# Two of the queries' five scalings on ScalarE, more warming matmuls, and a new order string

## What was changed

ScalarE scales tiles 0 and 1 of the queries' x, GpSimd the other three; a semaphore of its own tells TensorE of ScalarE's part. The waves after the step `beta` go from 1 to 3, and 7 are added after the first weight's turn. ORDER is replaced.

```diff
+QUERIES_ON_ACT = (0, 1)
-WAVES_AFTER = {("beta",): 1, ("xturn", 0, 1): 3}
+WAVES_AFTER = {("beta",): 3, ("wturn", "wk"): 7, ("xturn", 0, 1): 3}
 ORDER = (
-    "lklllkkqkqkllllqqkqqkkkkklvkkkkkkqqqqqkklvqqqkklkkkkkkvkllkkkmevkkkkkkvmkekkkkkkkkmekkkkkkvkmmekkkmk",
+    "kklkqkqllqqkkqqlllllllkkkkvkkkkqqqkkqkkkkqqqqkkvkklkkkkvlkvkkemkkkklkvkekmkkkkkekkkmkkkkkkvkmmekkkkk",
...
 # GpSimd
-                        tiles = [(P if i < QT else RS, KB + i, xqp[:, i]) for i in range(QT + 1)]
+                        tiles = [(P if i < QT else RS, KB + i, xqp[:, i]) for i in range(QT + 1) if i not in QUERIES_ON_ACT]
...
 # ScalarE
+                elif step == ("scale", "q"):
+                    act.wait_ge(xqp_loaded, 16)
+                    act.wait_ge(rstd_ready, number["rstd", "q"] + 1)
+                    for i in QUERIES_ON_ACT:
+                        last = nc.scalar.activation(xqp[:, i], xqp[:, i], ACT.Identity, scale=rstd[:, KB + i:KB + i + 1])
+                    last.then_inc(queries_scaled, 1)
...
 # TensorE, xturn
                         pe.wait_ge(scaled, number["scale", which] + 1)
+                        if which == "q":
+                            pe.wait_ge(queries_scaled, 1)
...
 # TensorE, after xturn_mini and after project
+                    waves(WAVES_AFTER.get(step, 0))
```

More of the change, by code:

```diff
@@ L212 @@
 ORDER = (
-    "lklllkkqkqkllllqqkqqkkkkklvkkkkkkqqqqqkklvqqqkklkkkkkkvkllkkkmevkkkkkkvmkekkkkkkkkmekkkkkkvkmmekkkmk",
[L214 to L219, removed]
+    "kklkqkqllqqkkqqlllllllkkkkvkkkkqqqkkqkkkkqqqqkkvkklkkkkvlkvkkemkkkklkvkekmkkkkkekkkmkkkkkkvkmmekkkkk",
+    "kmmmeekkkkkkkmmmkmsekesmvvvmsmsmvmsppmsemvessvmmmsmvvmvmepkmspkevsevmmmmpsmppsmsmspsmmpkmspppmsmpeff",
+    "svmvspmvmmvvmmpmvmpvmvmvvmmvmmvvvmvmmmevvvfmmmmmvvfsmsmmsffespmsmpsmmspmssvmspsmspsmspsmspsmspsmspms",
+    "spvmssvmmmesespmsmpsefspsmsvmmsvfvmseppsmpmsmpsspmsfmpffmsfmsmfsmfsmspmsmpmfsfmsespffsemfsmmspsmspse",
+    "spsmspsmspsesmspsmspsmpmsmpsmspmmspmsspmsspmsmpmsdpssfpmspsfmspmsdmmdssdsffpsmsppsmfsdsfdsppdsspdsps",
+    "spdspsdspmsfsspmspsdsmpdspssmmmpmfsspmsspmsmsspdspmmpsmspsmsfsmpmsfdsmsfpdsmppmmsspsmsfsmspfssdppfmm",
+    "psssfppmffspffmssfffsppfsfsffssppffffspfsffppfffffffffffffff",
 )
@@ L418, in attention_mix @@
         scaled = sem("scaled")
+        queries_scaled = sem("queries_scaled")
         xT_ready = sem("xT_ready")
```

## The program it belongs to

```python
x = L0_attn_x                                   # (1, 4096, 256), 16 heads of 16
x = x + attention(layernorm(x), wq, wk, wv) @ wo.T      # causal softmax
x = x + ffn(layernorm(x), W_r, W_k, W_v, mu_r, mu_k)    # RWKV channel mix
# ffn: xr, xk = mixes of x and of x one token back
#      sigmoid(xr @ W_r) * (square(relu(xk @ W_k)) @ W_v)
```

## Baseline

| | before |
|---|---|
| median of 3 runs | 322.54 us |
| the profiled execution | 321.08 us, span 319.0 us |
| spans of the cores | 317.0 to 319.0 us |
| granted clock, mean | 0.998 to 1.000 |
| PE busy | 296.7 us (93%) |
| DVE busy | 246.0 us (77%) |
| ACT busy | 214.4 us (67%) |
| POOL busy | 72.9 us (23%) |
| chain that ended last | PE 59%, DVE 23%, issue 7%, ACT 6% |

### One profiled run, no edit

One profiled execution on the slowest core, in us unless ns is written; L12 is line 12 of the kernel. 1 busy time (PEld: TensorE's weight loads), 2 busy tenths in 40 slices (PEclk: granted clock), 3 DMA queues, 4 the chain that ended last, 5 costly groups with the idle time before them and its releaser, 6 DMA issues.

```text
span 319.0 us, 12204 instructions; the slowest of 8 cores (317.0 to 319.0 us)
## 1 busy us (share of the span) xinstructions
PE 296.7 (93%) x5208; PEld 178.7 (56%) x5208; DVE 246.0 (77%) x525; ACT 214.4 (67%) x309; POOL 72.9 (23%) x190
## 2 busy tenths in 40 slices
PE   8979999999989998999899999899999998989985
PEld 8745445466655664444564444434554466667773
DVE  4886999989999999975899977779886457553342
ACT  1345435366564226699878799887999988987823
POOL 5299978122111010002100021001200221120110
PEclk9999999999999999999999999999999999999999
DMA  6937853501015000000000100000000000000100
GB/s 153 301 124 231 309 197 110 205 12 39 2 70 152 2 2 3 2 2 5 4 2 2 34 3 2 4 2 2 6 2 3 2 4 7 22 4 8 31 18 16
DMA packets 9592, 16.72 MB, mean 52 GB/s; under 512 B 1572, under 2 KB 4628, under 8 KB 9508
## 3 DMA queue, kind: packets, MB, share of 16 engines
q1 hardware_dynamic: 9236, 15.80, 15.4%
q0 software_dynamic: 160, 0.08, 0.2%
q10 hardware_dynamic: 144, 0.07, 0.1%
HBM read 8.20 MB, written 0.53 MB: 27 GB/s over the span
## 4 chain that ended last, share of the span: by engine, by line
PE 59%; DVE 23%; issue 7%; ACT 6%; DMA 2%; POOL 2%; POOLq 0%; SPq 0%; DVEq 0%; ACTq 0%
DVE row_max L929 19%; PE ctx_ps L1221 17%; PE banks L1056 11%; PE banks L1119 9%; PE banks L1158 9%; PE banks L1139 5%; ACT probs L790 3%; PE banks L1265 3%; DMA values<-core_x 2%; PE banks L1102 1%; PE banks L1284 1%; ACT shared L790 1%; DVE bn L847 1%; PE banks L1171 1%; DVE shared L990 1%
## 5 line engine op out<-in xcount | busy, mean ns | idle before, releaser
L929 DVE TENSOR_REDUCE row_max<-banks 128x1 f32<-128x512 f32 x288 | 179.4, 682 | 33.5 <-PE banks L1158 23.6
L790 ACT ACTIVATE probs<-banks,pow_out 128x1008 f32<-128x1008 f32 (+3 forms) x118 | 115.5, 1026 | 17.5 <-PE banks L1056 16.0
L1056 PE MATMUL banks<-queries,keys 64*64 64x126 f16 (+3 forms) x1856 | 62.2, 238 | 5.3 <-ACT probs L790 1.6
L1158 PE MATMUL banks<-keys,queries 64*64 64x512 f16 (+3 forms) x704 | 58.8, 357 | 5.9 <-DVE row_max L929 3.4
L1221 PE MATMUL ctx_ps<-probs,values 128*32 128x126 f32 (+3 forms) x1304 | 58.5, 308 | 0.8 <-issue 0.7
L1056 PEld LDWEIGHTS banks<-queries,keys 64*64 64x64 f16 x1856 | 34.7, 106 | 37.3 <-ACT probs L790 12.5
L790 ACT ACTIVATE shared<-banks,pow_out 128x1008 f32<-128x1008 f32 (+2 forms) x46 | 47.4, 1063 | 8.0 <-PE banks L1056 7.8
L1221 PEld LDWEIGHTS ctx_ps<-probs,values 128*32 128x32 f32 x1304 | 32.0, 109 | 17.0 <-issue 10.4
L1158 PEld LDWEIGHTS banks<-keys,queries 64*64 64x64 f16 x704 | 19.9, 104 | 31.6 <-DVE row_max L929 12.9
L1139 PE MATMUL banks<-wvT,shared 128*128 128x256 f32 x128 | 34.5, 398 | 0.2 <-DVE row_max L929 0.2
L714 POOL TENSOR_SCALAR_AFFINE_SELECT probs<-probs 62x126 f32<-62x126 f32 x44 | 12.9, 293 | 87.0 <-ACT probs L790 87.0
(11 more groups left out here) (129 smaller groups left out, 260.9 us busy)
## 6 DMA issues: line engine op xcount, KB each, us to landing
keys<-halves SPq DMA_DIRECT2D x24, 256.0 KB, 2.5
values<-core_x SPq DMA_DIRECT2D x8, 512.0 KB, 6.5
shared<-core_xqp SPq DMA_DIRECT2D x1, 640.0 KB, 10.9
queries<-ctx_sb SPq DMA_DIRECT2D x2, 288.0 KB, 2.5
shared<-core_xq SPq DMA_DIRECT2D x4, 126.0 KB
out<-shared SPq DMA_DIRECT2D x4, 126.0 KB
keys<-core_key_rows SPq DMA_DIRECT2D x12, 32.0 KB
queries<-core_query_rows SPq DMA_DIRECT2D x1, 288.0 KB, 13.2
```

The lines of the kernel that those rows point to most:

```text
L790: nc.scalar.activation(probs(step[1:])[:, :, 0:w], banks[:, first:first + 2, 0:w], ACT.Exp, scale=pow_out[:, 5:6]).then_inc(probs_ready, 1)
L929: nc.vector.reduce_max(row_max[R, g][:, e, n, c:c + 1], bank, AXX).then_inc(max_done, 1)
L1056: last = nc.tensor.matmul(out[head_rows(half, 64), e, at:at + width_of(R) - first], keys_of(g, h, e, P * kb + 64 * half, 64), by_run(queri ...
L1158: last[e] = nc.tensor.matmul(out[e][head_rows(x, 64), at:at + w], queries_of(g, x, e, slice(RS * r, RS * (r + 1))), keys_of(g, x, e, T * c ...
```

## Measured

Run time went up by 0.69%.

The changed kernel takes 324.15 us (median of 29 runs), against 322.25 us for the kernel before in the same series (29 runs). The ratio is 1.0069, with a 95% interval of 1.0049 to 1.009: slower by 0.7%, or 2.2 us. In some executions of most of the kernels here, pairs of cores ran throughout at a mean granted clock of about 0.91 (0.83 at the lowest) and the time was about 5% longer or more; the medians of the times count these executions, while the ratios, the spans and the times of one or two runs leave them out.

What follows compares the result with a forecast made beforehand. Up to some 30 us, TensorE's order and what it waits for were taken to set the pace. 322.5 + 2.4 (late start) - 0.7 (rest of the string) = 324.2 us, range 319.8 to 328.

Steps and rivals of the forecast that it cites:

- The division of the scalings: Queries' x at the beginning: GpSimd scales three tiles in 1.4 us instead of five in 2.33, taking 0.9 us off.
- Chunk 0's first tiles are scaled late: VectorE at the beginning: does the queries' statistics first, so chunk 0's first tiles come at 16.3 instead of 12.4 us.
- ScalarE's copies of chunk 0's turns wait behind its scalings: ScalarE at the beginning: scales the queries before copying chunk 0's turns, so the copies come after 18.3 us.
- The sum of the hole, 3.7 - 0.9 - 0.4 = 2.4 us: TensorE's start: 3.7 us projection leaves the wait; 0.9 (scalings) and 0.4 (wait for queries' copies) return; 2.4 us late.
- A late start passes through: After the beginning: TensorE dense, VectorE full from 80 to 120 us, so the 2.4 us delay reaches the end.
- The rest of the string wins 0.7 us back: ORDER after the beginning: wins back 0.7 us, an estimate from the small idle left.
- The way to a gain: New order of maxima, scores, sums: closing 5 of VectorE's 23.6 us waits gives about 319 us; chance of faster 0.12.

## Review

### Why the prediction was right in its sum, and what its steps were worth

The forecast was 324.2 us, 1.7 above before; measured are 324.15 us, a ratio of 1.0069 (1.0049 to 1.009), 1.9 us by the medians and 2.2 by the ratio. The main cause of the loss is the beginning of the new plan: chunk 0's projection used to be ready early and to fill TensorE's wait for the queries' x, and TensorE now does it only after the queries' turns. From the start of the queries' statistics to chunk 1's projection it takes 15.6 us instead of 13.6, and that reaches the end. With the first 56 letters, the old waves and the old scaling put back, and the other 604 letters still new, the distance was 13.6 us again and the time 1.0001 of before (0.9965 to 1.0038). With the new beginning and the old rest the distance was 15.6 us, and the median of the eight cores ended 2.0 us later than before.

- **The division of the scalings ends GpSimd's part 0.9 us earlier: right.** Its scalings fell from 2.33 to 1.42 us, and the queries' turns start 5.65 us behind the statistics, from 6.54. Alone it is worth nothing to the end. With ScalarE's part put at a harmless place in the old order the time was 0.9994 of before (0.9974 to 1.0014), as the casts behind it came late and TensorE waited 0.74 us for them elsewhere.
- **Chunk 0's first tiles are scaled late, since VectorE does the queries' statistics first: it happened, but with the copies late anyway it adds nothing on a core at full clock.** There VectorE scaled them from 14.61 us and the turns were done at 16.25, while ScalarE was free to copy them only at 17.25. It makes TensorE idle there, which matters for the clock (below).
- **ScalarE's copies of chunk 0's turns wait behind its scalings: it happened, but isn't what holds the projection in the new order.** With all five scalings on GpSimd these copies were done at 17.06 us, and the projection still started at 19.89, behind the queries' turns; the distance grew to 16.5 us. But in the changed kernel the copies are done at 18.30 us and the projection starts at 18.83, so with this wait left in, another place in TensorE's order alone would win 0.5 us at most. In the old order the same wait does bind. There, with the division made as in the change, TensorE stood for 4.99 us and the time was 1.0169 of before (1.0128 to 1.021). So in the old order the division at this place costs 5.4 us, and the new order that comes with it here loses about 2.
- **The sum of the hole, 3.7 - 0.9 - 0.4 = 2.4 us: right in mechanism, too large.** Measured are 1.97. The projection takes 3.53 us from its start to the next step's (18.83 to 22.36 on core 4), not 3.7, and what came back beside the 0.89 is 0.67, not 0.4: the wait of 0.46 for the queries' copies, and 0.21 in small differences, of which half is the projection of the queries, no longer cut in two (3.43 us instead of 3.54).
- **A late start passes through: right.** Core 3 starts chunk 1's projection 3.4 us later and ends 3.2 later; over the seven cores whose clock stayed full at the beginning it is 2.2 and 1.7 us, and the 0.5 between them is the size of what the new rest wins (next). With the old order and the division ahead of the copies, 6.0 us more at the beginning (5.3 to 6.5) made the median core 5.9 us later at the end.
- **The rest of the string wins 0.7 us back: about right on a core at full clock, but none of it is seen in the time.** With the new rest behind the old beginning the median core ended at 316.6 us, from 317.1, so 0.5 us earlier; the time of the slowest core was 1.0001 of before, within 1.2 us to either side. By these parts the whole change costs the median core 2.0 - 0.5 = 1.5 us, and the forecast sum had 2.4 - 0.7 = 1.7; measured in the time are 1.9 to 2.2. So the close fit of the total is in part luck: falls of the clock on the slowest core (below) stand in no term of it. In the two profiled executions the median core ended 2.1 us later, 320.0 from 317.9; that isn't held against the 1.5, as the kernel before alone differs by 0.9 us from chip to chip.
- **The way to a gain, VectorE waiting less for the maxima matmuls: not taken.** On the same core these waits were 23.6 us before and 25.0 after.
- **Left out: the clock.** In the new order nothing but waves covers a late landing of the queries' x. On core 5 it was used only at 14.05 us, TensorE idled 2.12 us, the granted clock fell to 0.50, the lower level of 1.2 GHz, and 0.86 us more were lost by 22 us; this core, 324.4 us, set the profiled time. The Trainium skill, "TensorE: Matmul & The Clock Gate", Part 1, says that the default state of the array is throttled and that activity releases it; the traces here agree: a wait, then matmuls at half speed, then 1.00 again. But core 3 idled 2.43 us at nearly the same time and kept 1.00, so a wait of this size can go either way. The clock also fell late in this execution: core 0's clock stood at 0.50 from 288 to 290 us, core 5's at 0.54 from 290 to 292. A mean clock of 0.995 or less is found on 52 of 200 cores of the changed kernel, and on 9 of 208 before; these cores take 321.5 us and the others 319.7, and one of them was the slowest in 22 of 25 executions.

What stays open: whether loading chunk 4 of x at the very start, ahead of chunk 0's placing, delays the queries' x. It was tried, but the landing varied between executions by more than the 0.5 us in question. Nor was the number of waves tried by itself, nor TensorE's order, nor the late scaling of chunk 0's first tiles. Why low mean clocks are more frequent than before is open too, and where the clock fell is known for the profiled execution alone. There, between 270 and 298 us, TensorE stands still for 1.06 to 1.33 us on seven of eight cores; before it was at most 0.90, with either half of the plan put back at most 0.88, and with both halves new and all five scalings on GpSimd again 1.07 to 1.34 on seven cores. So the wait comes with both halves new; that the falls follow from it isn't shown, and the counts before come from other series.

### What to carry to other kernels

When an engine waits for late data, ask what independent work stood in that wait before you reorder. Work moved from in front of the wait to behind it costs its whole length less what the change shortens elsewhere: here 3.53 us of projection, less 0.67 (mostly another wait that went) and 0.89 (the queries' turns, which came sooner). Giving a share of a job to another engine isn't free either, where the plan fixes the order of each engine's steps: what stands behind that share (here the copies, or the casts) waits for the share's inputs too. Measure the distance from a common event, not from time zero, when a landing varies by 2 us from core to core; here that made a 2 us effect exact to some 0.03 us on all cores at full clock. And read the median core beside the slowest: it showed a gain of 0.5 us that the time of the slowest core hid.

### What the runs showed of the hardware that was not expected

The distance of 13.60 or 15.59 us between two events, with work of four engines between them, agreed within 0.03 us on all cores at full clock, while DMA landings ahead of it varied by more than 2 us. A wait of 4.99 us on TensorE cost more than its length: the next eight matmuls took 6.39 us instead of 3.70. With waves of ones in the wait, an idle stretch of 0.47 to 1.65 us ahead of chunk 0's turns left the clock at 1.00 on six cores.
